# The same work of a small vision transformer in another order on all four engines

### Which function is being tuned?

```python
# x: 64 images, 3 x 96 x 96, f32; 36 patches of 16x16 each, 768 numbers per patch
z = _layernorm(patches, ln1_g, ln1_b)
z = jnp.einsum('bnp,pe->bne', z, W_proj) + b_proj            # 768 -> 256
z = _layernorm(z, ln2_g, ln2_b)
z = jnp.concatenate([cls, z], axis=1)                        # 37 tokens
h = z + pos_emb
h = _layernorm(h + attention(h, Wq, bq, Wk, bk, Wv, bv, Wo, bo))     # 16 heads of 16
# second block: attention over W_qkv, no output projection, plus experts
gate = jax.nn.softmax(x @ W_gate + b_gate, axis=-1)
top_g, top_i = jax.lax.top_k(gate, TOP_K)                    # 2 of 8
expert_out = jnp.einsum('bsd,edf->bsef', x, W_experts) + b_experts
moe_out = jnp.einsum('bsef,bse->bsf', expert_out, combine)
h = _layernorm(h + attn_out + moe_out)
```

### What does the change do?

The calls stay the same; only their order in the lists of GpSimd, ScalarE, TensorE and VectorE is another. The functions are untouched. The waits inside them still hold, so every call waits for the same data as before. The core of the diff:

```diff
@@ -339,34 +339,34 @@
                     pool.tensor_tensor(side[0:m, t, :], scaled[0:m, q, k, :], other, ALU.add).then_inc(side_made, 1)
 
             inverse_root(0, 0)
+            inverse_root(0, 1)
             ones_in()
-            inverse_root(0, 1)
             make_table()
             inverse_root(0, 2)
             inverse_root(1, 0)
             residual_bias(0)
             inverse_root(1, 1)
-            residual_bias(1)
             inverse_root(1, 2)
             experts_rest(0)
+            residual_bias(1)
             residual_bias(2)
             experts_rest(1)
-            experts_rest(2)
             inverse_root(2, 0)
             tokens_rest(0)
+            experts_rest(2)
             inverse_root(2, 1)
             weigh(0)
             inverse_root(2, 2)
             add_scaled(0, 0)
             tokens_rest(1)
             tokens_rest(2)
+            experts_rest(3)
             weigh(1)
-            experts_rest(3)
             add_scaled(0, 2)
+            inverse_root(3, 0)
             weigh(2)
             add_scaled(1, 0)
             add_scaled(1, 2)
-            inverse_root(3, 0)
             add_scaled(2, 0)
             inverse_root(3, 1)
             add_scaled(2, 2)
@@ -494,61 +494,61 @@
             turned_pixels(2)
             act.wait_ge(zeros_made, 3)
             turned_tokens(0)
+            keys(0)
             turned_tokens(1)
-            keys(0)
             queries(0)
+            values(0)
             turned_tokens(2)
-            round_experts(0)
-            values(0)
             exps(0)
             keys(1)
             queries(1)
+            round_experts(0)
+            turned_probs(0)
+            values(1)
+            exps(1)
+            turned_outputs(0)
             round_experts(1)
-            values(1)
-            turned_probs(0)
-            exps(1)
-            round_experts(2)
-            turned_outputs(0)
             turned_probs(1)
             exps(2)
-            round_experts(3)
+            round_experts(2)
             turned_probs(2)
             turned_outputs(1)
             exps(3)
             turned_normed(0)
             round_tokens(0)
+            turned_probs(3)
+            round_experts(3)
+            gate_exps(0)
+            keys(2)
             turned_outputs(2)
-            turned_probs(3)
-            keys(2)
-            gate_exps(0)
+            values(2)
             turned_outputs(3)
-            values(2)
             queries(2)
             turned_normed(1)
             scale_experts(0, 0)
             turned_weights(0)
             turned_normed(2)
+            round_tokens(1)
             gate_exps(1)
-            round_tokens(1)
             round_tokens(2)
             exps(4)
             gate_exps(2)
             keys(3)
             values(3)
             queries(3)
+            turned_probs(4)
+            turned_weights(1)
             scale_experts(0, 2)
-            turned_probs(4)
             exps(5)
+            exps(6)
             turned_probs(5)
-            turned_weights(1)
-            turned_weights(2)
-            exps(6)
             scale_experts(1, 0)
             turned_probs(6)
             scale_experts(1, 2)
             exps(7)
+            turned_weights(2)
+            scale_experts(2, 0)
             turned_probs(7)
-            scale_experts(2, 0)
             scale_experts(2, 2)
 
         @block.tensor
@@ -749,32 +749,32 @@
             for k in range(WARM):
                 pe.matmul(bank(TURN)[:, 0:IDLE], idle[:, 0:P], idle[:, :], start=True, stop=True)
 
+            turn_pixels(0)
             embed_bias(0)
             embed_bias(1)
-            embed_bias(2)
-            turn_pixels(0)
             embed(0)
             turn_pixels(1)
+            embed_bias(2)
             embed(1)
             turn_pixels(2)
             turn_tokens(0)
             embed(2)
+            keys_in(0)
             turn_tokens(1)
-            keys_in(0)
             queries_in(0)
             values_in(0)
             turn_tokens(2)
             scores(0)
             keys_in(1)
             queries_in(1)
+            turn_probs(0)
             values_in(1)
             turn_values(0)
             scores(1)
-            turn_probs(0)
+            outputs(0)
             turn_values(1)
-            outputs(0)
+            turn_values(2)
             scores(2)
-            turn_values(2)
             turn_outputs(0)
             turn_probs(1)
             project(0)
@@ -786,12 +786,12 @@
             outputs(2)
             turn_normed(0)
             turn_probs(3)
+            gates(0)
             turn_outputs(2)
             keys_in(2)
-            gates(0)
             outputs(3)
+            values_in(2)
             project(1)
-            values_in(2)
             turn_outputs(3)
             queries_in(2)
             project(2)
@@ -803,8 +803,8 @@
             turn_normed(2)
             scores(4)
             gates(2)
+            turn_values(4)
             keys_in(3)
-            turn_values(4)
             values_in(3)
             turn_probs(4)
             queries_in(3)
@@ -813,24 +813,24 @@
             turn_values(6)
             scores(5)
             outputs(4)
+            turn_weights(1)
             experts(0, 3)
+            scores(6)
+            attend(0)
+            turn_probs(5)
             experts(1, 0)
-            turn_probs(5)
-            scores(6)
-            turn_weights(1)
+            scores(7)
             outputs(5)
-            turn_weights(2)
-            attend(0)
             experts(1, 1)
             turn_values(7)
             turn_probs(6)
             experts(1, 2)
+            turn_weights(2)
             outputs(6)
-            scores(7)
             attend(1)
             experts(1, 3)
+            experts(2, 0)
             turn_probs(7)
-            experts(2, 0)
             experts(2, 1)
             experts(2, 2)
             outputs(7)
@@ -1035,12 +1035,12 @@
             pixel_stats(1)
             pixel_mean(1)
             normal_pixels(1)
-            pixel_stats(2)
             projected_stats(0)
             projected_mean(0)
+            pixel_stats(2)
             pixel_mean(2)
+            normal_pixels(2)
             centred(0)
-            normal_pixels(2)
             tokens(0)
             projected_stats(1)
             projected_mean(1)
@@ -1055,16 +1055,16 @@
             spread_keys(1)
             block_values(0)
             less_max(1)
+            divide(0)
             block_values(1)
-            divide(0)
             less_max(2)
             block_values(2)
             residual(0)
             divide(1)
             less_max(3)
             normed(0)
+            block_values(3)
             divide(2)
-            block_values(3)
             logits(0)
             divide(3)
             residual(1)
@@ -1077,34 +1077,34 @@
             logits(1)
             less_max(4)
             logits(2)
-            choose(1)
             block_values(4)
             spread_keys(3)
+            choose(1)
             block_values(5)
             block_values(6)
             less_max(5)
+            choose(2)
             divide(4)
-            choose(2)
             add_experts(0, 3)
             less_max(6)
             add_side(0)
+            add_attended(0)
+            finish(0)
             divide(5)
-            add_attended(0)
+            add_experts(1, 1)
+            less_max(7)
             block_values(7)
-            add_experts(1, 1)
-            finish(0)
             divide(6)
-            less_max(7)
             add_attended(1)
+            add_side(1)
             last_normed(0)
-            add_side(1)
             add_experts(1, 3)
+            add_experts(2, 1)
             finish(1)
-            add_experts(2, 1)
             divide(7)
             add_attended(2)
+            last_normed(1)
             add_side(2)
-            last_normed(1)
             add_experts(2, 3)
             finish(2)
             last_normed(2)
```

### Where does the old version spend its time?

The page is one execution under the profiler, slowest core; times in us unless marked ns, Lnnn a source line. Parts: engine busy times, 40 slices in busy tenths (PEclk is TensorE's granted clock), DMA queues, the critical chain, the costliest instruction groups (busy, mean ns, idle before and its releaser), DMA issues.

```text
span 93.8 us, 2352 instructions; the slowest of 8 cores (91.9 to 93.8 us)
## 1 busy us (share of the span) xinstructions
PE 83.8 (89%) x707; PEld 66.0 (70%) x707; DVE 57.0 (61%) x147; ACT 41.0 (44%) x102; POOL 38.2 (41%) x81
## 2 busy tenths in 40 slices
PE   3999898989999999979999999999999999999500
PEld 2775556878889878768996699877858767756200
DVE  3142348463753889794578788449774878442840
ACT  3200704482588976756351547761245322413000
POOL 3038034663367647322036543995313072066030
PEclk9999759999999999999999999999999999999996
DMA  0789999998300000000000000000000001000011
GB/s 8 152 159 275 265 271 354 362 334 322 157 9 3 0 7 0 0 0 7 0 0 0 0 7 3 0 0 0 7 0 0 0 7 30 5 3 0 3 49 49
DMA packets 2254, 6.68 MB, mean 71 GB/s; under 512 B 249, under 2 KB 1058, under 8 KB 2114
## 3 DMA queue, kind: packets, MB, share of 16 engines
q1 hardware_dynamic: 2242, 6.53, 24.0%
HBM read 6.22 MB, written 0.31 MB: 70 GB/s over the span
## 4 chain that ended last, share of the span: by engine, by line
PE 81%; DVE 7%; issue 5%; ACT 1%; POOL 1%; POOLq 1%; DVEq 0%; ACTq 0%
PE ps L743 18%; PE ps L630 13%; PE ps L593 11%; PE ps L750 7%; PE ps L691 5%; PE ps L665 5%; PE ps L677 5%; PE ps L651 4%; PE ps L702 3%; PE ps L728 3%; PE ps L725 2%; PE ps L601 2%; PE ps L585 2%; ACT xT L486 1%; PE ps L710 1%
## 5 line engine op out<-in xcount | busy, mean ns | idle before, releaser
L306 POOL TENSOR_TENSOR we_lo<-we,we_hi 128x512 fp32r<-128x512 f32 x8 | 10.0, 1274 | 5.7 <-ACT we_hi L448 5.7
L486 ACT ACTIVATE xT<-ps,cst 128x111 f32<-128x111 f32 (+1 forms) x18 | 6.2, 437 | 12.0 <-PE ps L574 12.0
L593 PE MATMUL ps<-wp,xT 128*111 128x256 f32 (+1 forms) x36 | 10.1, 439 | 1.1 <-ACT xT L486 1.1
L288 POOL TENSOR_SCALAR var_eps<-mv 111x1 f32<-111x1 f32 (+1 forms) x12 | 2.3, 189 | 19.5 <-DVE mv L852 8.2
L593 PEld LDWEIGHTS ps<-wp,xT 128*111 128x111 f32 (+1 forms) x36 | 6.5, 189 | 3.9 <-issue 3.0
L417 ACT ACTIVATE prob<-prob 101x592 f32<-101x592 f32 x8 | 5.6, 698 | 7.3 <-DVE prob L920 7.3
L743 PE MATMUL ps<-we_hi,tT_hi 128*111 128x512 f32 (+1 forms) x24 | 8.6, 440 | 0.1
L630 PE MATMUL ps<-tT,wb 128*128 128x74 f32 (+1 forms) x48 | 8.2, 314 | 0.0
L908 DVE TENSOR_TENSOR vbd<-ps,cst 111x512 f32<-111x512 f32 x8 | 5.4, 688 | 4.0 <-PE ps L651 4.0
L750 PE MATMUL ps<-idle 128*128 128x256 f32 x16 | 6.4, 585 | 1.6 <-DVE idle L1027 1.6
L691 PEld LDWEIGHTS ps<-vbd,pT 111*64 111x64 f32 (+2 forms) x192 | 6.2, 125 | 2.1 <-issue 1.8
(11 more groups left out here) (97 smaller groups left out, 158.9 us busy)
## 6 DMA issues: line engine op xcount, KB each, us to landing
we<-in_we SPq DMA_DIRECT2D x1, 2048.0 KB, 17.0
wp<-in_wp SPq DMA_DIRECT2D x2, 384.0 KB, 7.9
wa<-in_wa SPq DMA_DIRECT2D x1, 768.0 KB, 11.3
wb<-in_wb SPq DMA_DIRECT2D x1, 768.0 KB, 18.0
xt<-in_xt SPq DMA_DIRECT2D x2, 336.0 KB, 8.9
rows<-in_rows SPq DMA_DIRECT2D x1, 336.0 KB, 10.5
wa<-in_wa SPq DMA_DIRECT2D x1, 256.0 KB, 11.7
xt<-in_xt SPq DMA_DIRECT2D x1, 240.0 KB, 3.3
```

The lines of the kernel that those rows point to most:

```text
L306: pool.tensor_tensor(we_lo[:, i, cut], we[:, i, cut], we_hi[:, i, cut].bitcast(F32), ALU.subtract).then_inc(welo_made, 1)
L486: act.activation(xT[t][:, f, :], bank(PIXELS[t][half])[:, k * m:(k + 1) * m], ACT.Identity, scale=cst[:, C_G + f:C_G + f + 1], bias=cst[:, ...
L593: last = pe.matmul(bank(EMBED[t])[0:ROWS[t], 0:D], xT[t][:, f, :], wp[:, f, :], start=False, stop=(f == FC - 1))
```

### How fast was the old version?

| | |
|---|---|
| median of 3 runs | 95.56 us (95.56 to 95.74) |
| profiled execution | 95.35 us, span of its slowest core (core 2) 93.8 us |
| TensorE busy | 83.8 us, 89% of the span |
| VectorE, ScalarE, GpSimd busy | 57.0, 41.0, 38.2 us |
| chain that ended last | TensorE 81%, VectorE 7%, issue 5% |
| HBM read | 6.22 MB |

### What was predicted before the run?

TensorE was taken to bound the kernel from about 14 to 88 us, with gain possible only at the start. 95.56 less 0.6 us gave 94.9 to 95.0; predicted 94.9 us, range 94.0 to 95.9.

### Faster or slower?

Run time went up by 2.6%.

The new order takes 98.94 us (median of 4 runs, 97.68 to 99.83) against 95.62 us in the same session: slower, where 94.9 us was forecast. The ratio of after to before is 1.0264 (95% interval 1.0175 to 1.0354), so the loss is clear of noise, though not that it is over 2%. The median is over all four executions; the ratio leaves the disturbed ones out, and by it the new order stands at 98.1 us.

What follows compares the result with a forecast made beforehand.

Steps and rivals of the forecast that it cites:

- the wait for tok: In the attention part, around TensorE's wait for tok, the new order may win or lose 0.2 us.
- the tail behind the last expert product: Work behind the last expert product, at the kernel's end: the new order changes none of it.
- The start: First pixels' transposes ahead of the biases: first projection starts some 0.8 us earlier, core 2 gains about 0.6 us.
- The transposes: At the start, transposes of the first pixels begin at about 8.0 us instead of 9.35, ahead of the biases.
- the slowest core's low clock: Core 2 at the start: first projection's twelve matmuls take 4.47 us, the second's 2.81; even so, about 0.6 us gained.
- The third bias: At the start, about 0.5 us, falls into TensorE's 0.4 us wait for xT and costs next to nothing.
- The third tile's pixels: Their statistics move behind two short operations, but they are normalised well before the second tile's projection ends.
- The strongest way to the other side: TensorE idles up to 1.5 us before second tile's transposes, clock falls, 1.7 us paid: about 96.6 us; slower had 0.21.

### Why was the prediction wrong?

**What bounds the kernel was right; what a new order can lose was missed.** It was said that TensorE, nearly always busy from 14 us on, sets the time, and that the change can only gain where TensorE waits. The other half, that it can lose wherever an operand that was ready in time no longer is, was given 0.2 us. That is the step that failed: "in the attention part the new order may win or lose 0.2 us around the wait for tok". The main cause of the loss is six new waits of TensorE behind the first scores. On cores at full clock, the stretch from the first scores to the last matmul grew from 62.08 to 64.42 us; the six waits are 2.7 us, and 0.55 us of old ones are gone.

This is shown by runs and not only by reading. With the new order for the start alone, and everything behind the first scores as before, the kernel took 95.38 us, ratio 0.9983. With the whole new order, but TensorE given matmuls on zeros in three of its waits, no core of the profiled execution was at low clock before its last matmul, and the kernel still took 98.02 us, ratio 1.0241 (1.0214 to 1.0268), where the change itself measured 1.0264 (1.0175 to 1.0354). Putting back the calls around the second tile's output projection took away the wait of 0.6 us for the third tile's normalised tokens, and 0.7 us from cores at full clock (63.7 instead of 64.4 us from the first scores to the last matmul); the ratio was 1.0195 (1.0126 to 1.0263), which alone isn't clear of noise. Putting back the late part, from the outputs of the fifth pair of images on, took 0.95 us from a core at full clock (34.64 instead of 35.58 us from the second block's first scores to the last matmul).

It was also said that the tail behind the last expert product stays as it is. It grew from 5.8 to 6.0 us, as VectorE now finishes an earlier tile ahead of the last one's sum; with the late part put back it was 5.8 us again.

**The start: right in its first steps, too large in the sum.** The transposes were to start at 8.0 us, did so at 8.04, and the second tile's at 13.3 us instead of 14.7 on the slowest core. That no core fell to half clock at the start was not in the sum, which had it low; nothing measured here explains it, and that part is luck. But a gain of 0.6 us was taken from the slowest core's low clock alone, as if the others were all shorter. With the start alone the kernel took 95.38 us against 95.56 (ratio 0.9983, 0.9960 to 1.0005): a core whose projection weights landed late, with TensorE waiting 1.48 us for them, starts the second tile at 13.84 us at full clock and takes over as the slowest, at 93.3 us. The term was 0.6 us and measured 0.2, within the noise. Two more of its steps missed. The third bias was to cost next to nothing and cost 0.17 us (1.30 instead of 1.13 us from the second tile's transposes to its projection). The third tile's pixels were to be normalised well before the second tile's projection ends, but were ready only at 17.80 us, so that TensorE could turn them from 18.05 us on; another 0.25 us went there. So of 0.9 us at the second tile's transposes, 0.4 were left at the first scores.

**The strongest way to the other side: right size, wrong place.** It said that the clock might fall behind a wait at the start and cost 1.7 us. With the new order the clock did fall on three of eight cores, and cost 1.7 us there (10.79 instead of 9.10 us between the first two scores of the second block), but at 55 us and not at the start. It made the slowest cores of the profiled execution, 97.1 us against 95.1 at full clock. How much it adds to the comparison of times is not settled: without falls, but with waits as long, the kernel took 98.02 us, and there a core at full clock with late landings, its first scores at 26.07 us, ended at 96.5 us.

**What the low clock can do by itself.** In two other mixes of the orders it was the larger part. With the first attention block in the new order and everything behind it as before, the two new waits are 0.9 us, yet the kernel took 98.23 us (ratio 1.0284, 1.0224 to 1.0343), three of eight cores at half clock for 3.4 us; with work on zeros in these waits it was 96.85 us (ratio 1.0173, 1.0098 to 1.0248) and two cores, a difference within the noise. With that block as before and the rest new, a core at full clock was 0.4 us shorter than with the whole new order, and the time the longest, 99.48 us: seven of eight cores at half clock for 3.4 or 6.8 us. So the parts of an order don't add up, and what fixes the moment of the fall stays open.

### What carries over to other kernels?

When the engine that bounds a kernel is busy nine tenths of the time, a reordering has little to win and much to lose: for each call that moves earlier, ask in the trace by how much its operands were early, and count the work that used to lie between the producer and it. Look at the lists of the helper engines the same way, since a copy of 1.1 us put ahead of the one that TensorE needs next is a wait. And read the gain of a start against the second slowest core, not only against the slowest.

### What was not expected of the hardware?

- TensorE's clock fell to half without any long pause: in the new order with the first attention block as before, TensorE of one core was busy 2.59 of 3.00 us ahead of the fall, and no pause from 24 us to there was longer than 0.32 us. The four matmuls of the second tile's output projection then took 1.97 us instead of 1.12.
- The number of cores that fall in mid-kernel differed from order to order: none of eight with the start alone, three with the whole change, seven with the whole change but its first attention block as before, in one profiled execution each. It differs from execution to execution as well: three of ten executions with the start alone took 97.6 to 101.0 us, with one core each at 96.1 to 99.5 us and a mean clock of 0.94 to 0.97.
- VectorE's normalisation of the third tile, 111x256, took 0.73 us where GpSimd was adding 74x256 from 51.67 us on for 0.72 us, and 0.41 us where GpSimd began its addition later. The Trainium skill, "SBUF — State Buffer", section "SBUF: two separate sides", says that GpSimd and some instructions of VectorE share one pair of ports, which the first to start holds for its whole instruction. The trace agrees in direction: VectorE ended at 52.54 us, 0.15 us behind the end of GpSimd's addition at 52.39. A full wait and then 0.41 us of work would have ended at 52.80, so not all of the operation was held back. The loss of 0.3 us is half of TensorE's wait for this tile.
